# Written-out loops, a plain scatter of complete sums and paired layer-norm inverses in a five-part graph network

**Trace summary.** One profiled execution on the slowest core, in us unless ns is written; L12 is line 12 of the kernel. 1 busy time (PEld: TensorE's weight loads), 2 busy tenths in 40 slices (PEclk: granted clock), 3 DMA queues, 4 the chain that ended last, 5 costly groups with the idle time before them and its releaser, 6 DMA issues. The chain is left out here.

```text
span 6431.9 us, 114430 instructions
## 1 busy us (share of the span) xinstructions
PE 4232.4 (66%) x20838; PEld 3092.7 (48%) x20838; DVE 3971.9 (62%) x13563; ACT 3524.8 (55%) x9054; POOL 4047.9 (63%) x4449
## 2 busy tenths in 40 slices
PE   1222226999435666599988889977578880078785
PEld 0111113455224555477776678866467770044443
DVE  4444444666667888777763466655577771287776
ACT  0111113444786888788874445546656660078887
POOL 2777777775457666455546556657456656567776
PEclk8555557999556777799999999997699995599998
DMA  5222225744785666599997789976589991044443
GB/s 204 44 44 44 44 44 91 129 131 129 232 261 162 207 211 207 188 304 333 334 324 267 263 296 353 357 276 197 159 269 319 321 293 16 10 129 130 132 130 99
DMA packets 789947, 1235.12 MB, mean 192 GB/s; under 512 B 254262, under 2 KB 398078, under 8 KB 788152
## 3 DMA queue, kind: packets, MB, share of 16 engines
q1 hardware_dynamic: 641608, 1015.13, 47.3%
q0 software_dynamic: 148208, 218.65, 15.3%
HBM read 580.93 MB, written 656.29 MB: 192 GB/s over the span
## 5 line engine op out<-in xcount | busy, mean ns | idle before, releaser
L486 POOL DMA_INDIRECT g_got<-rows,srcb x588 | 584.3, 994 | 555.3 <-DVE g_diff L2165 417.0
L486 POOL DMA_INDIRECT g_seen<-sd,srcb x588 | 567.7, 966 | 249.2 <-issue 191.1
L486 POOL DMA_INDIRECT g_got<-rows,hidx x588 | 592.0, 1007 | 179.2 <-issue 178.9
L2336 PE MATMUL g_pY<-g3w,g_dT 128*128 128x512 f32 (+1 forms) x1568 | 554.4, 509 | 0.0
L486 POOL DMA_INDIRECT l_got<-x,edge_idx x393 | 372.9, 949 | 243.7 <-DVE l_bu L1398 140.5
L640 PE MATMUL e_psT<-ident,e_acc 128*128 128x128 f32 x196 | 92.9, 474 | 627.5 <-DVE e_acc L595 627.5
L665 ACT ACTIVATE e_attv<-e_logit,batt 128x1 f32<-128x1 f32 x196 | 57.7, 294 | 755.8 <-DVE e_logit L582 755.8
L486 POOL DMA_INDIRECT e_xs<-in_x,e_slot x392 | 379.8, 969 | 119.4 <-issue 112.1
L2336 PEld LDWEIGHTS g_pY<-g3w,g_dT 128*128 128x128 f32 x1568 | 304.7, 199 | 221.7 <-issue 204.0
L1550 PE MATMUL g_bank<-g2d,g_hx 128*128 128x264 f32 x1568 | 407.8, 390 | 0.0
L640 PEld LDWEIGHTS e_psT<-ident,e_acc 128*128 128x128 f32 x196 | 35.8, 183 | 743.0 <-DVE e_acc L595 389.7
(11 more groups left out here) (514 smaller groups left out, 14546.4 us busy)
## 6 DMA issues: line engine op xcount, KB each, us to landing
g_pre<-home_pre SPq DMA_DIRECT2D x198, 264.0 KB
rows<-g_h SPq DMA_DIRECT2D x198, 256.0 KB
rows<-l_hh SPq DMA_DIRECT2D x98, 512.0 KB, 4.9
turned<-l_hhT SPq DMA_DIRECT2D x98, 512.0 KB
g_hx<-turned SPq DMA_DIRECT2D x98, 512.0 KB
rows<-g_hh SPq DMA_DIRECT2D x98, 512.0 KB
turned<-g_hhT SPq DMA_DIRECT2D x98, 512.0 KB
accd<-g_acc SPq DMA_DIRECT2D x196, 256.0 KB
```

The lines of the kernel that those rows point to most:

```text
L486: return pool.indirect_dma_start(dst, None, table, bass.IndirectOffsetOnAxis(idx, 0))
L2336: last = pe.matmul(to, dT[:, k % 2, kb, t * P:(t + 1) * P], rhs, start=(kb == 0), stop=(kb == KB - 1))
```

**Old kernel.**

- time, median of three (lowest to highest): 6443.96 us (6438.09 to 6451.24)
- profiled execution: its own time, its span: 6433.94 us, 6431.9 us
- busy in the span: PE, DVE, ACT, POOL: 66%, 62%, 55%, 63%
- mean granted TensorE clock: 0.805 of full speed
- instruction queues (q14 and q8): 99 packets of 0.81 MB and 32 of 0.52 MB in all
- first edge stage, 300 to 900 us: POOL, DVE busy: 79 to 80%, 40 to 41%
- first graph layer, 2100 to 2500 us: DVE, ACT, POOL busy: 82 to 83%, 81 to 83%, 65 to 67%
- layer 2 at 2900 to 3300 us, two attention layers at 3800 to 4200 and 4700 to 5200 us: DMA share: 1.00; 1.00 to 1.02; 0.95 to 0.98
- last attention layer, 5700 to 6300 us: POOL busy: 76.5 to 76.8%

**Task.**

```python
# part 0: gated messages, summed by destination (then a GRU and a batch norm)
att = sigmoid(xs @ W_att[:d] + xd @ W_att[d:] + b_att)       # xs = x[src], xd = x[dst]
messages = (xs @ W_msg + b_msg) * att
aggregated = segment_sum(messages, dst, num_segments=num_nodes)
...
# part 1: graph convolution
agg = segment_sum(x[src], dst, num_segments=x.shape[0])
x = layernorm(x + relu(agg @ W.T + b))                        # the next part norms its input again
```

**Modification.** It does three things. `turns` and `weave` no longer make hardware loops: every place is written out. In the first edge stage the scatter no longer adds. It writes complete sums to their rows, with indices beyond the table for the rows that are not to be written (the bounds check drops them); every result is also stored to a new table `resd` by SyncE, and at the end one gather fetches from it the leading sums of the partitions, and a second product on TensorE adds these to the sums that run across partitions. GpSimd's index comes straight out of a table, and ScalarE's copy of the index goes. In `layer1` the square roots (ScalarE) and the inverses (VectorE) are made at every second unit for two units at once; the steps behind them move one or two places later.

`weave` is changed in the same way as `turns`.

```diff
+        K["resd"] = dram("resd", (P * T, D))
...
@@ -392,36 +393,14 @@
 
 def turns(eng, count, ring, stages, step=None, per=0, start=0, tail=()):
 
-
-
-    if start == count:
-        return
-    lags = max(lag for _, lag in stages)
-    first, peel = start // ring, -(-lags // ring)
-
-    def whole(i, k, edge):
+    places = max([count + lag for _, lag in stages] + [at + 1 for at, _ in tail])
+    for place in range(start, places):
         for f, lag in stages:
-            back, slot = divmod(k - lag, ring)
-            if not edge or start <= ring * (i + back) + slot < count:
-                f(i + back, slot)
-
-    for i in range(first, first + peel):
-        for k in range(ring):
-            whole(i, k, True)
-    with eng.Fori(first + peel, count // ring) as i:
-        if step:
-            step.loop(i - (first + peel), int(per * ring))
-        for k in range(ring):
-            whole(i, k, False)
-    if step:
-        step.done(count // ring - first - peel)
-    end = max([count + lags] + [at + 1 for at, _ in tail])
-    for i in range(count // ring, -(-end // ring)):
-        for k in range(ring):
-            whole(i, k, True)
-            for at, f in tail:
-                if at == ring * i + k:
-                    f()
+            if start <= place - lag < count:
+                f(*divmod(place - lag, ring))
+        for at, f in tail:
+            if at == place:
+                f()
 
 
 def prime(eng, *sems):
...
+def scatter(pool, table, idx, src):
+
+    return pool.indirect_dma_start(table, bass.IndirectOffsetOnAxis(idx, 0), src, None, bounds_check=NPAD - 1, oob_is_err=False)
...
+            @block.sync
+            def _(sp):
+                rows = K["resd"].rearrange("(p t) d -> t p d", t=T)
+
+                def keep(i, k):
+                    sp.wait_ge(s_res, upto(i, k))
+                    sp.dma_start(rows[RING * i + k], res[:, k, :]).then_inc(s_resst[k], 16)
+
+                turns(sp, T, RING, [(keep, 0)])
+
...
 
                 def put(i, k):
-                    pool.wait_ge(s_oslot, i * RING + (k + 1))
                     pool.wait_ge(s_res, upto(i, k))
-                    pool.sem_inc(s_go, 1)
-                    scatter_add(pool, target, out_slot[:, k, :], res[:, k, :]).then_inc(s_put[k], 16)
+                    scatter(pool, target, K["sidx"][:, RING * i + k:RING * i + k + 1], res[:, k, :]).then_inc(s_put[k], 16)
...
                 turns(pool, T, RING, [(fetch, 0), (put, RING)])
                 for k in range(RING):
+                    pool.wait_ge(s_resst[k], 16 * ITERS)
+                gather(pool, lead[:, :], K["resd"], K["lead_idx"][:, :]).then_inc(s_lead, 16)
+                for k in range(RING):
                     pool.wait_ge(s_put[k], 16 * (ITERS + 1))
                 pool.wait_ge(s_fin, 1)
-                scatter_add(pool, target, K["fin_idx"][:, :], fin[:, :]).then_inc(s_finput, 16)
+                scatter(pool, target, K["last_sidx"][:, :], fin[:, :]).then_inc(s_finput, 16)
                 pool.wait_ge(s_finput, 16)
...
                     v.wait_ge(s_mm, upto(i, k))
                     v.wait_ge(s_put[k], 16 * i + 16)
+                    if i:
+                        v.wait_ge(s_resst[k], 16 * i)
...
-                pe.matmul(psF[:, 0:D], K["LL"][:, :], res[:, RING - 1, :], start=True, stop=True).then_inc(s_finp, 1)
+                pe.wait_ge(s_lead, 16)
+                pe.matmul(psF[:, 0:D], K["LL"][:, :], res[:, RING - 1, :], start=True, stop=False)
+                pe.matmul(psF[:, 0:D], K["LFn"][:, :], lead[:, :], start=False, stop=True).then_inc(s_finp, 1)
...
-                    act.wait_ge(s_put[k], 16 * i + 16)
-                    act.copy(out_slot[:, k, :], K["scat_idx"][:, bass.ds(i * RING + k, 1)]).then_inc(s_oslot, 1)
...
 
-                def b_inverse(i, k, n=2):
-                    v.wait_ge(s_broot, upto(i, k))
-                    step(v.reciprocal(binv[:, k, :], broot[:, k, :]))
-                    v.tensor_tensor(K["irs2B"][:, bass.ds(2 * RG * i + 2 * k, 2)], broot[:, k, 2:4], binv[:, k, 0:2], ALU.mult)
-                    v.scalar_tensor_tensor(bshift[:, k, :], bmv[:, k, :, 0], -1.0, binv[:, k, 2:4], ALU.mult,
+                def b_inverse(i, k):
+
+                    if k % 2:
+                        two = slice(k - 1, k + 1)
+                        at = 2 * (RG * i + k - 1)
+                        v.wait_ge(s_broot, upto(i, k))
+                        step(v.reciprocal(binv[:, two, :], broot[:, two, :]))
+                        v.tensor_tensor(K["irs2B"][:, at:at + 4].rearrange("p (k t) -> p k t", k=2), broot[:, two, 2:4],
+                                        binv[:, two, 0:2], ALU.mult)
...
 
                 def inverse(i, b):
-                    v.wait_ge(s_root, upto(i, b))
-                    step(v.reciprocal(inv[:, b, :], root[:, b, :]))
-                    v.tensor_tensor(irs[:, b, :], root[:, b, PER:], inv[:, b, 0:PER], ALU.mult)
-                    v.scalar_tensor_tensor(shift[:, b, :], mv[:, b, :, 0], -1.0, inv[:, b, PER:], ALU.mult, ALU.mult).then_inc(s_inv, 1)
+
+                    if b % 2:
+                        two = slice(b - 1, b + 1)
+                        v.wait_ge(s_root, upto(i, b))
+                        step(v.reciprocal(inv[:, two, :], root[:, two, :]))
+                        v.tensor_tensor(irs[:, two, :], root[:, two, PER:], inv[:, two, 0:PER], ALU.mult)
+                        v.scalar_tensor_tensor(shift[:, two, :], mv[:, two, :, 0], -1.0, inv[:, two, PER:], ALU.mult,
...
                 def inverse2(i, b):
-                    v.wait_ge(s_root2, upto(i, b))
-                    step(v.reciprocal(inv2[:, b, :], root2[:, b, :]))
-                    v.scalar_tensor_tensor(shift2[:, b, :], mv2[:, b, :, 0], -1.0, inv2[:, b, :], ALU.mult, ALU.mult).then_inc(s_inv2, 1)
+                    if b % 2:
+                        two = slice(b - 1, b + 1)
+                        v.wait_ge(s_root2, upto(i, b))
+                        step(v.reciprocal(inv2[:, two, :], root2[:, two, :]))
+                        v.scalar_tensor_tensor(shift2[:, two, :], mv2[:, two, :, 0], -1.0, inv2[:, two, :], ALU.mult,
+                                               ALU.mult).then_inc(s_inv2, 2)
...
-                def b_roots(i, k, n=2):
-                    act.wait_ge(s_bmv, upto(i, k))
-                    act.activation(broot[:, k, 0:n], bmv[:, k, 0:n, 1], ACT.Sqrt, bias=K["eps"][:, 0:1])
-                    act.activation(broot[:, k, 2:2 + n], bmv[:, k, 0:n, 1], ACT.Sqrt, scale=1.0 + EPS,
+                def b_roots(i, k):
+                    if k % 2:
+                        two = slice(k - 1, k + 1)
+                        act.wait_ge(s_bmv, upto(i, k))
+                        act.activation(broot[:, two, 0:2], bmv[:, two, :, 1], ACT.Sqrt, bias=K["eps"][:, 0:1])
+                        act.activation(broot[:, two, 2:4], bmv[:, two, :, 1], ACT.Sqrt, scale=1.0 + EPS,
...
 
                 prime(act, s_accT, s_broot, s_bc, s_root, s_c, s_cT, s_root2, s_x3, s_x3T)
-                turns(act, U, RG, [(b_take, 0), (take, AL + 3), (roots, AL + 1), (b_roots, 2), (rows, AL + 2), (roots2, AL + 5),
-                                   (rows2, AL + 6), (b_rows, 3), (take3, AL + 7)],
-                      tail=[(U + 5, lambda: b_take(XI, XK, 1)), (U + 6, lambda: b_roots(XI, XK, 1)),
-                            (U + 7, lambda: b_rows(XI, XK, 1))])
+                turns(act, U, RG, [(b_take, 0), (take, AL + 4), (roots, AL + 1), (b_roots, 2), (rows, AL + 3), (roots2, AL + 6),
```

More of the change, by code:

```diff
@@ L445, in tile_upto @@
     return PER * RG * i + (PER * b + t + 1 + PER * RG)
-BODY = 8
 def weave(eng, stages, step=None, tail=()):
-    def whole(r, q, edge):
+    places = max([offset + stride * count for _, offset, stride, _, count, _ in stages] + [at + 1 for at, _ in tail])
+    for place in range(places):
         for f, offset, stride, first, count, _ in stages:
[L457 to L482, removed]
+            j, left = divmod(place - offset, stride)
+            if left == 0 and 0 <= j < count:
+                f(*divmod(first + j, RG))
+        for at, f in tail:
+            if at == place:
+                f()
 def gather(pool, dst, table, idx):
@@ L491, in next_index @@
     return K["edge_idx"][:, bass.ds(i * RING + (k + RING), 1), :].rearrange("p a b -> p (a b)")
-def scatter_add(pool, table, idx, src):
-    return pool.indirect_dma_start(table, bass.IndirectOffsetOnAxis(idx, 0), src, None, compute_op=ALU.add)
+def scatter(pool, table, idx, src):
+    return pool.indirect_dma_start(table, bass.IndirectOffsetOnAxis(idx, 0), src, None, bounds_check=NPAD - 1, oob_is_err=False)
 def edges(nc, K, tag, table, weight, target):
@@ L516, in edges @@
         prime_tile = sb("prime", [P, RING, 4])
-        slot, out_slot = sb("slot", [P, RING, 2], I32), sb("oslot", [P, RING, 1], I32)
+        slot = sb("slot", [P, RING, 2], I32)
         xs = sb("xs", [P, RING, X + W])
@@ L520, in edges @@
```

(78 more changed lines are left out.)

**Forecast.** It took GpSimd to bound the first edge stage and VectorE the first graph layer: 6444 - 120 - 70 = 6254 us, with -10 for the rest and +10 for instruction fetches. Range 6185 to 6335 us.

**After the run.** New time over old: 1.0111, so slower.

The changed kernel takes 6515.26 us (6512.12 to 6519.32, four runs) against 6443.34 us before; the ratio is 1.0111, 95% interval [1.0093, 1.0128]. The time was forecast to fall by 190 us and rose by 72. The profiled execution has a span of 6513.6 us and shows PE, DVE, ACT and POOL busy for 65, 60, 53 and 60% of it; the plain scatter of the last attention layer is as it was.

A forecast was written before the change was run, and what follows sets the result against it.

The forecast's parts named there:

- VectorE never waits for another engine: First graph layer: one unit follows the last on VectorE, so its own work sets the pace.
- GpSimd's 1.28 us of waiting: First graph layer: GpSimd waits 1.28 us a unit for VectorE, so it doesn't become the limit first.
- single term for this layer: First graph layer: paired inverses and the loop's edge together save 0.7 x 98 = 70 us.
- The paired inverses: First graph layer, VectorE: eight small operations, 1.28 us a unit, halved when made for two units, saving 0.6 us a unit.
- The first edge stage: GpSimd sets the pace; a plain scatter cuts a tile from about 4.46 to 3.85 us, 0.61 x 196 = 120 us.
- The loop's edge in the layer: First graph layer: the walk starts 0.74 us late once in four units; writing it out may give 0.1 us a unit.
- the rest of the kernel: Loops' edges elsewhere matter little: -10 us for the rest, against +10 us for instruction fetches.
- The strongest way to the other side: Engines run dry of instructions in some 1600 us of DMA-saturated stages: 15% costs 240 us, about 6490 us; slower at all 0.10.

**Why the prediction was wrong.**

- **The main cause.** In the first graph layer ScalarE's normalising step was moved one place later (a place is one step of the written order, one unit further on), to give the paired inverses time. GpSimd's add waits for that step of four units ago, because its output u has four slots, and GpSimd issues the layer's gathers behind the add. The loop from the gathers through VectorE's walk (its running sum over the gathered rows), the steps behind it and ScalarE's normalising back to the gathers had three places to go round in and was left with two: 18.9 us over two units, 9.43 us a unit instead of 7.41. That layer took 204 us more. With u in eight slots and nothing else different the kernel took 6273 us instead of 6515; with the new order alone and no pairs it stayed at 6517 us in its one run.
- **The three parts of the change.** Written-out loops alone brought the kernel from 6433.8 to 6387.07 us, 47 us less. With the plain scatter added, and the first graph layer as before, it took 6267.01 us, another 120 us less. The new order and the pairs in that layer then cost about 240 us (by the ratios to the kernel before, 1.0111 against 0.9741), which leaves the 72 us that were measured.
- **The step that failed.** The forecast rested on "VectorE never waits for another engine" in this layer. That was true of the trace before (from 2050 to 2550 us its waits name no other engine) and was carried over to the changed order, where VectorE's walk waited 175.4 of the same 500 us for gathered rows. The forecast looked at what each engine does in a unit, and took GpSimd's 1.28 us of waiting as room to spare, but never counted, for each buffer, how many places lie between its writer and the reader that frees it. The diff changed just those numbers. Its single term for this layer, 70 us less, came out as 204 us more.
- **The paired inverses were also mis-sized.** The forecast had 0.6 us a unit, 60 us. With u widened the layer ran at 6.95 us a unit with pairs, against 7.01 us with single inverses and the old order. A second loop held it: gathers, walk, VectorE's sum, and the next gathers, which wait for that sum of four units ago; the inverses come behind the sum and are no part of the loop. With the gathered tile in eight slots too, pairs took 6.61 us a unit; single inverses in the old order, with the gathered tile alone in eight slots, took 6.87. The kernels took 6233 and 6261 us: 28 us for the pairs. How much of what the wider gathered tile gave is owed to a VectorE copy that became shorter at the same time (680 to 392 ns on average) stays open.
- **The first edge stage was right.** 120 us were forecast from 1622 ns for the adding scatter against 1010 ns for a plain one elsewhere in the kernel, with GpSimd as the limit. The scatter came out at 1018 ns, and the two runs that differ in it alone lie 120 us apart. Against the kernel before the stage is 113 us shorter, because the written-out loops lengthened its gathers (969 ns before, 999 ns with written-out loops alone, 979 ns in the changed kernel).
- **The loops were undersized, in the good direction.** The loop's edge in the layer was put at 0.1 us a unit, from one late start of the walk in four units, and the rest of the kernel at nothing net. In the trace before, the walk started late 53 times in the some 67 units from 2050 to 2550 us, by 19.6 us in all. Written-out loops alone made the kernel 47 us faster (ratio 0.993 [0.9914, 0.9947]); the layer's walk went from 7.41 to 7.00 us a unit, 39 us. Part of it is at the walk's start, where the average gap fell from 0.32 to 0.08 us a unit, and part inside the iterations, where the gap between the two halves of the walk fell from 0.15 to 0.04 us. The first edge stage lost 12 us.
- **The strongest way to the other side was named wrongly.** The forecast's main rival, at 6490 us, was that engines run short of instructions in stages that fill the DMA queues. That its time lies near the measured one is chance. Instruction traffic rose from 1.33 to 5.62 MB, but the layer behind (658 us before and after, from the clearing of its running sum to its last stores) and the attention part (3035 us before, 3030 us after, from its first gather to its last scatter) show no price. The Trainium skill, in "Runtime: NRT & Kernel Launch", section "Instruction fetch mechanics", says that an engine streams a long program by itself and that the cost at a block's boundary is mostly hidden; the times of these two stages agree.

**What to carry to other kernels.**

When a change moves a step later in a software pipeline, write down for each buffer the place where it is written, the place where it is last read, and the number of slots. A loop that goes round through another engine's in-order program gets (slots minus that distance) places, and one more where, as behind the add here, what is issued after the write belongs to the next place. For u this was 4 - 2 + 1 = 3 and became 4 - 3 + 1 = 2; for the gathered tile it is 4 - 2 = 2. The loop's length over those places is a floor for every engine in it. Here one place less cost 204 us in a layer where no engine had become busier. Test such a loop by doubling the slots of one buffer before any instruction is made cheaper: an instruction that lies outside the tightest loop gives nothing until that loop is open.

**What the runs showed of the hardware.**

A VectorE copy of 128 x 2 elements took 152 ns at its shortest and 1.03 us when it started 0.2 us into a GpSimd add of two SBUF tiles, and it ended with that add (2204.06 against 2204.03 us); over 2000 to 2400 us its mean was 680 ns in the run with u widened and 348 ns with single inverses and the old order. With u and the gathered tile both widened, three more copies ended within 0.03 us of an add (at 2214.68, 2228.18 and 2248.34 us). The Trainium skill, "SBUF — State Buffer", section "SBUF: two separate sides", calls the port pair that VectorE and GpSimd share an exclusive lock, held for a whole instruction; these rows agree with it.

An adding scatter of 128 rows held GpSimd for 1622 ns and a plain one for 1018 ns, both among gathers of 969 to 979 ns on average.
